# Routed rows of a mixture of experts: transposed by DMA from SBUF to SBUF in place of TensorE and ScalarE

**Profiler page.** One profiled execution on the slowest core, in us unless ns is written; L12 is line 12 of the kernel. 1 busy time (PEld: TensorE's weight loads), 2 busy tenths in 40 slices (PEclk: granted clock), 3 DMA queues, 4 the chain that ended last, 5 costly groups with the idle time before them and its releaser, 6 DMA issues.

```text
span 4514.7 us, 90882 instructions; the slowest of 8 cores (4464.6 to 4514.7 us)
## 1 busy us (share of the span) xinstructions
PE 4343.3 (96%) x35258; PEld 3286.8 (73%) x35258; DVE 1565.0 (35%) x4258; ACT 1067.1 (24%) x1939; POOL 780.5 (17%) x841
## 2 busy tenths in 40 slices
PE   2899999999999999999999999999999999999998
PEld 2777777676777777677777777777777777777775
DVE  6676676666410000000000000000000166666666
ACT  3333443333122222222112222222212111111111
POOL 0000000000122222222332222222222100000000
PEclk6999999999999999999999999999999999999999
DMA  8878778672461823926528571271711745444444
GB/s 154 158 143 140 158 133 155 127 162 95 84 174 50 176 83 79 212 58 134 161 63 218 100 210 48 70 196 43 201 41 39 266 178 181 180 180 180 180 179 165
DMA packets 177488, 626.61 MB, mean 139 GB/s; under 512 B 81744, under 2 KB 82000, under 8 KB 134736
## 3 DMA queue, kind: packets, MB, share of 16 engines
q0 software_dynamic: 117168, 354.23, 36.7%
q1 hardware_dynamic: 59904, 266.59, 16.6%
HBM read 1512.33 MB, written 262.67 MB: 393 GB/s over the span
## 4 chain that ended last, share of the span: by engine, by line
PE 82%; DVE 8%; DMA 6%; issue 3%; ACT 1%; DVEq 0%; POOL 0%; SPq 0%; another core or an unknown queue 0%; ACTq 0%; POOLq 0%
PE ps L313 55%; PE ps L337 24%; DMA xb<-x 4%; PE ps L362 2%; DVE st L679 1%; DMA x_d<-xb 1%; DMA wdn<-wdn_d,wix 1%; DVE st L646 1%; DVE xb L674 1%; PE ps L292 1%; DVE st L623 0%; DVE rsm L574 0%; DVE rsm L572 0%; DVE ln L576 0%; ACT yat L503 0%
## 5 line engine op out<-in xcount | busy, mean ns | idle before, releaser
L313 PE MATMUL ps<-xT,wgu 128*128 128x256 bf16 x24992 | 2784.3, 273 | 11.1 <-issue 5.9
L313 PEld LDWEIGHTS ps<-xT,wgu 128*128 128x128 bf16 x24992 | 2445.1, 98 | 317.3 <-issue 15.8
L337 PE MATMUL ps<-wdn,act 128*128 128x512 bf16 x6248 | 1401.3, 379 | 3.6 <-DMA wdn<-wdn_d,wix 3.6
L603 DVE TENSOR_TENSOR act<-sil,ps 128x256 bf16<-128x256 f32 x605 | 253.1, 421 | 2413.6 <-ACT sil L457 2252.9
L337 PEld LDWEIGHTS ps<-wdn,act 128*128 128x128 bf16 x6248 | 600.5, 98 | 669.0 <-issue 5.1
L457 ACT ACTIVATE sil<-ps 128x256 f32<-128x256 f32 x605 | 229.8, 382 | 1740.3 <-PE ps L313 1625.7
L1110 POOL DMA_INDIRECT wgu<-wgu_in,wix x429 | 424.1, 989 | 1177.7 <-PE ps L313 895.2
L486 ACT ACTIVATE ys<-ps 128x512 f32<-128x512 f32 x440 | 261.3, 594 | 317.0 <-PE ps L337 307.4
L495 ACT ACTIVATE xT<-ps 128x1024 bf16<-128x1024 bf16 x220 | 224.8, 1023 | 355.4 <-PE ps L362 355.4
L1114 POOL DMA_INDIRECT wdn<-wdn_d,wix x156 | 154.2, 988 | 658.2 <-PE ps L337 655.6
L1065 POOL DMA_DIRECT2D xb<-x x32 | 17.4, 550 | 944.8 <-DVE xr L687 599.8
(11 more groups left out here) (137 smaller groups left out, 1662.4 us busy)
## 6 DMA issues: line engine op xcount, KB each, us to landing
yr_d<-ys SPq DMA_DIRECT2D x156, 512.0 KB
wdn_d<-wdn_in POOLq DMA_DIRECT2D x32, 1408.0 KB, 30.2
ysh_d<-ys SPq DMA_DIRECT2D x64, 512.0 KB
fy<-ysh_d SPq DMA_DIRECT2D x32, 1024.0 KB, 17.6
out<-frb SPq DMA_DIRECT2D x32, 1024.0 KB, 4.8
xb<-x POOLq DMA_DIRECT2D x32, 512.0 KB, 10.2
x_d<-xb SPq DMA_DIRECT2D x32, 512.0 KB, 5.9
xn_d<-xr SPq DMA_DIRECT2D x32, 512.0 KB, 4.1
```

What stands on the lines that cost most here:

```text
L313: m = t.matmul(bank[:, part * 256:(part + 1) * 256], wgu[i][:, hc * 256 + part * 128: hc * 256 + part * 128 + 128], xT[:, hc * 256:(hc + 1 ...
L337: m = t.matmul(bank[:, :], act[:, fc * 256 + tt * 128: fc * 256 + tt * 128 + 128], wdn[h4][:, fc * 512:(fc + 1) * 512], start=(fc == 0), s ...
L603: v.tensor_tensor(act[:, i * 256:(i + 1) * 256], sil[n % 2][:, :], bank[:, 256:512], op=ALU.mult).then_inc(v_act, 1)
```

**Starting point.**

| what | value |
|---|---|
| time, median of 3 runs | 4552.72 us (4548.02 to 4610.09) |
| the profiled execution | 4516.53 us; its span 4514.7 us (cores 4464.6 to 4514.7) |
| TensorE busy | 4343.3 us, 96% of the span |
| gate/up matmuls | 24992, 2784.3 us busy |
| down matmuls | 6248, 1401.3 us busy |
| transposes into xT on TensorE | 1760, 135.7 us busy |
| copies into xT on ScalarE | 220, 224.8 us busy |
| VectorE, ScalarE, GpSimd busy | 35%, 24%, 17% |
| chain that ended last | TensorE 82%, VectorE 8%, DMA 6% |

**Computes.**

```python
x = x + layernorm(attn(layernorm(x)))
x = x + layernorm(ffn(layernorm(x)))

def ffn(x):                                    # rows of 2048, E = 8, F = 1408
    scores = softmax(x @ gate_weight.T)
    topk_w, topk_idx = top_k(scores, 2)        # combine[t, e]: the two weights of row t
    gu  = einsum('th,efh->tef', x, gate_up_weights)
    act = silu(gu[..., :F]) * gu[..., F:]
    y   = einsum('tef,te,ehf->th', act, combine, down_weights)
    sgu = x @ shared_gate_up.T                 # the shared expert, width 2F
    return y + (silu(sgu[:, :2*F]) * sgu[:, 2*F:]) @ shared_down.T
```

**Change tried.** Blocks R0 to S0 - 1 no longer use TensorE, PSUM and ScalarE for the transposes. SyncE issues two DMA transposes per block (one for each 128 rows) from xr to xT, when all gate/up steps of the block before are done and the rows have landed; the first gate/up step of the block waits for them. The gather of rows waits for the transposes that last read its buffer. Besides, the copy of the gate's logits moves into the attention's last part, the first norm's statistics, the one-hot lists and the first loads are spread otherwise over the steps, ScalarE's attention norm comes later in the first two blocks, one store of x1 is issued earlier, and the casts of the shared expert's second half are issued in four lots after routed blocks 1, 2, 5 and 6 (one each after blocks 8 to 22 before).

```diff
@@ TensorE: gate_up
                 if i == 0:
-                    if B < S0:
+                    if B < R0:
                         t.wait_ge(a_xt, 4 * (B + 1))
+                    elif B < S0:
+                        t.wait_ge(d_xtt, 32 * (B - R0 + 1))
                     else:
                         t.wait_ge(d_xtl, 16 * (B - S0 + 1))
@@ TensorE: block_transposes
-                if j < R0:
-                    t.wait_ge(v_xn2, 2 * j + tt + 1)
-                else:
-                    t.wait_ge(d_xr[j % 2], 32 * ((j - R0) // 2 + 1))
+                t.wait_ge(v_xn2, 2 * j + tt + 1)
@@ TensorE: the loop (ScalarE's block_evict likewise)
-                    if 0 <= i - xt_at(k) < 4 and 1 <= k <= S0:
-                        block_transposes(k - 1, i - xt_at(k))
+                    if 1 <= i < 5 and 1 <= k <= NG:
+                        block_transposes(k - 1, i - 1)
...
@@ ScalarE: the loop
-                    if i == 4 and k < NG:
+                    if i == (4 if B >= 0 else 7) and k < NG:
                         attn_norm(k)
@@ VectorE: attn_tail2
                 inv_sqrt(ln3[:, 4:6], 2)
+                if k >= 1:
+                    logits(k - 1)
                 for tt in range(2):
                     v.tensor_scalar(xr[k % 2][:, tt * D:(tt + 1) * D], x[:, tt * D:(tt + 1) * D],
...
@@ VectorE: the loop
-                    if k + 1 < NG and 3 <= i < NF:
-                        ln1_stats(k + 1, i - 3)
+                    if k + 1 < NG:
+                        for c in {5: (0,), 6: (1,), 7: (2,), 8: (3, 4), 9: (5,), 10: (6,),
+                                  11: (7,)}.get(i, ()):
+                            ln1_stats(k + 1, c)
...
-                if 1 <= k <= NG:
+                if k == NG:
                     logits(k - 1)
@@ GpSimd: fetch_rows and the loop of routed blocks
-                g.wait_ge(p_xt, 4 * (j - 1))
+                if r >= 2:
+                    g.wait_ge(d_xtt, 32 * (r - 1))
...
-                if 8 <= j - R0 < 23:
-                    cast_shared(j - R0 - 8)
+                for i in {1: range(4), 2: range(4, 8), 5: range(8, 12),
+                          6: range(12, 15)}.get(j - R0, ()):
+                    cast_shared(i)
@@ SyncE
+            def transpose_rows(j):
+
+                y.wait_ge(p_gu, NF * j)
+                y.wait_ge(d_xr[j % 2], 32 * ((j - R0) // 2 + 1))
+                for tt in range(2):
+                    y.dma_start_transpose(apx(xT, tt * 128, [[256, HC], [1, 128]]),
+                                          xr[j % 2][:, tt * D:(tt + 1) * D]).then_inc(d_xtt, 16)
...
                 if B == S0 - 1:
-                    y.wait_ge(a_xt, 4 * S0)
                     load_xt(0)
+                if R0 <= B + 1 < S0:
+                    if B + 1 == R0:
+                        y.wait_ge(d_xts, 16 * NG)
+                    transpose_rows(B + 1)
                 if B >= 0:
                     store_half(B, 0)
                     store_half(B, 1)
```

More of the change, by code:

```diff
@@ L217, in build_program @@
         d_fl = [sem(f"d_fl{i}") for i in range(2)]
-        d_xtl = sem("d_xtl")
+        d_xtl, d_xtt = sem("d_xtl"), sem("d_xtt")
         d_out = [sem(f"d_out{i}") for i in range(2)]
@@ L230, in dn_bank @@
             return ps[DN[n % 2] if n < 8 * S0 else DN4[(n - 8 * S0) % 4]]
-        def xt_at(k):
-            return 4 if k == NG + 1 else 1
         def w_loads(B):
@@ L357, in block_transposes @@
                     t.wait_ge(v_rk, max(0, min(k - 1, NG)))
-                if b == 3 and j >= NG - 1:
+                if b == 3 and j == NG - 1:
                     t.wait_ge(a_xt, 4 * j + 2)
@@ L425, in _ @@
                         ranks(k - 2)
-                    if k == NG and i >= 2:
-                        lists(i - 2)
+                    if k == NG and i >= 4:
+                        lists(i - 4)
                     if k == NG + 1 and i == 6:
@@ L440, in _ @@
                         gate(k - 1)
-                    if k == NG and i <= 5:
-                        lists(9 + i)
+                    if k == NG:
+                        lists(7 + i)
                     if B >= 0:
@@ L536, in _ @@
                         residual(B - S0, 0)
-                    if 0 <= i - xt_at(k) < 4 and 1 <= k <= S0:
-                        block_evict(k - 1, i - xt_at(k))
+                    if 1 <= i < 5 and 1 <= k <= NG:
+                        block_evict(k - 1, i - 1)
                     if i in (5, 6) and k + 1 < NG:
@@ L993, in _ @@
                     if k == NG:
-                        if i == 0:
+                        if i == 2:
                             v.wait_ge(d_iot, 16)
                             split_ranks(0, NG - 2)
-                        if i <= 10:
-                            one_hots(i)
+                        if i >= 2:
+                            one_hots(i - 2)
                     if k == NG + 1:
@@ L1026, in _ @@
                     split_ranks(NG - 2, 1)
-                    for g in range(11, NG - 1):
+                    for g in range(10, NG - 1):
                         one_hots(g)
@@ L1142, in _ @@
             for k in range(NG - 2):
-                for i in range(6 * k, min(6 * k + 6, 15)):
-                    load_first(i)
+                for i in ((0, 1, 2, 3, 4, 5, 6), (7, 8, 9, 10, 11), (12, 13, 14))[k:k + 1]:
+                    for n in i:
+                        load_first(n)
                 g.wait_ge(d_x1[k % 2], 32 * (k // 2 + 1))
@@ L1156, in _ @@
                         g.wait_ge(v_tix, 1)
+                        g.wait_ge(p_xt, 4 * NG)
                         for p in range(2):
@@ L1231, in _ @@
                     store_xt(k - 1)
+                if k < NG:
+                    store_rows(k, x1_d, xb[k % 2], v_x1, d_x1[k % 2])
                 if B >= 0:
                     store_half(B, 2)
-                if k < NG:
-                    store_rows(k, x1_d, xb[k % 2], v_x1, d_x1[k % 2])
                 if B >= 0 and k < S0 + 1:
```

**After the run.** The kernel now needs 5.8% more time.

| | before | after |
|---|---|---|
| time, median | 4550.37 us (4 runs) | 4819.89 us (4 runs) |
| ratio, after to before | | 1.0578, 95% interval 1.0507 to 1.0649 |
| profiled execution; its span | 4516.53; 4514.7 us | 4793.38; 4791.8 us |
| spans of the eight cores | 4464.6 to 4514.7 us | 4651.1 to 4791.8 us |

The ratio leaves out executions in which the clock of a whole die was lowered; one such, of 5331.05 us, lies in the median of after.

A forecast was written before the change was run, and what follows sets the result against it. The prediction took TensorE to bound the kernel where the change acts: 4552.7 - 70 (transposes removed) + 32 (late landings) - 25 (attention waits) = 4490 us, range 4445 to 4640 us.

The forecast's parts named there:

- TensorE sets the end of a routed block, and 70 us of transposes leave its path: 39 routed blocks: four groups of transposes of 0.45 us each leave TensorE, which bounds the kernel there; 70 us saved.
- The transposes must fit into the 19 us of the down products, and do so in most blocks: Routed blocks: with one xT buffer, DMA transposes run between last and next gate/up product, 19 us, mostly hidden.
- The guess of 13 us for both: Routed blocks: xT's two transposes land in 13 us, at half the rate of a plain 1 MB load's 6.5 us.
- In about 8 blocks the transposes land late, by some 4 us each: 32 us: About 8 of 39 routed blocks: new expert weights load during down products, delaying transposes some 4 us each; 32 us lost.
- 25 us from earlier logits and other statistics: Attention stage: earlier logits copy and reordered statistics relieve part of TensorE's 18.5 us and 43.7 us waits; 25 us saved.
- The strongest other way: 25 us in every block, 4690 us: Routed blocks: 25 us transposes make each wait 6 us, 234 us less 95 saved; about 4690 us; slower by over 2%: 0.24.

**Why the prediction was wrong.**

The main cause of the 5.8%: a DMA transpose moves its 512 KB in pieces of 256 bytes, and while a new expert's weights load, the two queues get equally many packets through (1050 and 1050 in 32 us), 0.27 MB of the transposes beside 8.84 MB of weights, so that most of the pieces get through only when the load has drained. A transpose lands in 5.6 us by itself and, on core 7, in 41 to 98 us beside such a load; TensorE waits for that eight times, 249 to 348 us on a core. With plain copies of the same bytes in 4096-byte rows, nothing transposed, these waits were 0.3 to 4.6 us (the kernel took 4458 us); with plain copies in pieces of 256 bytes, again nothing transposed, they were 247 to 339 us (the kernel took 4747 us).

Point by point:

- *TensorE sets the end of a routed block, and 70 us of transposes leave its path.* Right: an undisturbed block went from 59.2 to 57.4 us, and 39 x 1.8 = 70 us.
- *The transposes must fit into the 19 us of the down products, and do so in most blocks.* Right: 31 of 39 blocks had no such wait. The guess of 13 us for both was generous: about 7 us, 5.6 for one and the second issued 1.4 us later.
- *In about 8 blocks the transposes land late, by some 4 us each: 32 us.* This step failed. The eight blocks were named rightly, and so was what the transposes would meet there; the size was wrong ninefold, 296.5 us on the slowest core, 37 us each. The term was sized by a plain load of 1 MB that lands in 6.5 us and by the DMA engines' mean busy share of 0.6 to 0.9, as if a late transfer lost time in proportion. The share was a mean over 113 us; in the 44 us that mattered it was full. And a plain load says nothing of 2048 pieces for each transpose: before the change the hardware queue had 59904 packets, after it 222144, which makes 2080 for each of the 78 transposes, and while the load ran they got through one for one with its packets.
- *25 us from earlier logits and other statistics.* Right in kind, too small for the slowest core: its attention stage became 51 us shorter, most of it the wait for yat, from 43.7 to 9.9 us. On the core of each pair that had waited less it became 13 to 18 us shorter.
- *What the sum left out.* The attention's gain took away a distance between neighbouring cores: before, one core of each pair waited less for yat (17.9 us on core 6, 43.7 us on core 7), and the pairs entered the last stage 25 to 41 us apart. After, all left attention within some 4 us of each other, and the waits for the transposes set the distance: cores 0 and 1 waited 259.7 and 291.0 us and came to the last stage 36 us apart, cores 6 and 7 waited 295.5 and 296.5 us, came 0.3 us apart and lost 91 us in it, 59 of them in TensorE's busy time at a granted clock of 0.93 in place of 0.99. In the kernel with the transposes back on TensorE, gathers put ahead of the last stage to hold back the odd cores undid such a loss (1012 to 946 us for cores whose distance went from 2 to 24 us; some 19 us of that is the stage's later start in that kernel) and made one where there had been none (957 to 1002 us at one block's length). With the transposes back on TensorE alone, the kernel came to a ratio of 1.0073 (0.9999 to 1.0148): the other edits' 51 us went into this, and, on four cores, into one wait of some 40 us for weights behind a lot of casts.
- *The strongest other way: 25 us in every block, 4690 us.* The side was right and the form was not: 41 to 98 us in eight blocks, nothing in the others.

The sum with what was measured on the slowest core: -51 for attention, -70 for the transposes, +296.5 of waits, +10 more in the routed stage (the eight gate/up stages right after such a wait took 39.9 to 41.2 us in place of 38.43, 17 us in all, less some 5 us of other idle time that went), +91 in the last stage: +277, as the spans say (4791.8 - 4514.7).

The Trainium skill, "DMA: Bandwidth & Descriptors", section "Issuing engines are not separate DMA queues", says that transfers started by different engines run on the same 16 DMA engines and interleave. The trace agrees: SyncE's transposes and GpSimd's weights moved 1050 packets each in the same 32 us, with the engines full. The Trainium skill, "Advanced Engine Details and Errata", section "X-Bar Transpose (TRN2)", says that transposes by DMA are as fast as regular ones; here that holds for a transpose by itself against a plain copy in equal pieces (5.6 and 6.0 us), less so against one in 4 KB rows (3.7 us), and not against the latter beside a load.

What stays open: what two neighbouring cores share in the last stage, and what lowered the granted clock there when they were 0.3 us apart or less. That the two queues take turns packet by packet is read from their equal counts; the trace as read here does not tell the order on a single DMA engine. A transpose kept from running beside a load was not tried.

**What to carry to other kernels.**

Before work is handed to DMA, look at what the DMA engines carry at the very moment when the new transfer must land, not at the mean of a slice, and count its pieces as well as its bytes: 512 KB in 256-byte pieces took 41 to 98 us beside a weight load, and plain copies in 4 KB rows at the same moments cost TensorE next to no wait. Beside a load, what counted was how many bytes each packet carried. A longer window did not help (ratio 1.0698 with a second xT buffer), since pieces issued a block earlier waited through the load as well. And a gain in an early stage can put cores in step and be lost in a later one, so compare every core's stages, not the slowest core alone.

**What the runs showed of the hardware.**

- Two DMA queues with work at the same time got about as many packets through, though of unequal size: 1050 and 1050 in 32 us, of 8.4 KB and 256 bytes on average, and with the plain copies in 4 KB rows 357 and 277 in 15 us, of 7.4 and 3.8 KB.
- SyncE stays on a DMA transpose while its pieces are held up: on core 7, 3.1 us is the median of one instruction, 96.3 us the longest. With plain copies in 4 KB rows the median was 0.56 us and, on core 6, the longest 0.65 us.
- Two neighbouring cores that run the last stage (DMA share 0.51 to 0.54) in step slow each other. Over the kernels before and after, with the transposes back on TensorE, with either plain copy and with the single casts, it took 957 to 964 us at 18 to 44 us apart, 965 to 988 us at 8 to 13 us, 1007 to 1014 us at 2 to 4 us, and 1046 to 1050 us at 0.3 us or less. Two cores of different pairs did not: cores 0 and 4 of the kernel after entered it 0.6 us apart and took 957.6 us each.
- In that stage TensorE's granted clock fell as well where the cores were 0.3 us apart or less (a mean of 0.93 over the stage), and not at 2 to 4 us (0.99). On core 7 it was 1.00 (2.4 GHz) up to 4018 us, in a stretch in which TensorE stood idle for 4 to 5 us in 60; from 4018 us on the mean lay between its two levels of 1.2 and 2.4 GHz, 0.81 from 4070 to 4116 us, and a gate/up stage took 46.21 in place of 38.43 us. What lowered it was not tried. The rows are core 7 of the kernel after; the last three columns are granted clock, DMA share and GB/s.

```profile
3940.00:4000.00 60.00, 55.42 (x430) 41.47 (x427) 33.79 (x71) 7.89 (x13) 4.49 (x4) 1.00 0.55 176
4000.00:4018.00 18.00, 16.64 (x141) 13.59 (x139) 13.99 (x41) 2.90 (x3) 0.00 (x0) 1.00 0.01 1
4018.00:4047.00 29.00, 28.58 (x225) 23.97 (x226) 11.92 (x22) 4.61 (x10) 3.96 (x4) 0.85 0.96 298
4070.00:4116.00 46.00, 46.00 (x353) 38.12 (x351) 20.45 (x45) 7.24 (x12) 3.96 (x4) 0.81 0.67 206
```
